# Half 1 of the last head group: granules 4 to 6 turned by VectorE and DMA instead of TensorE, and new instruction orders on all five engines

## The chip, the cores and the metric

The kernel runs on all 8 cores of one Trainium2 chip. The metric is the device time of the slowest core in microseconds (us). Each core has five engines with an instruction queue of its own: TensorE (PE in the profile, with its weight loads as PEld), VectorE (DVE), ScalarE (ACT), GpSimd (POOL) and SyncE (SP), which here only issues DMAs. A core takes one of the two sequences of the batch and 256 of its 1024 rows: 32 rows out of each block of 128.

## The reference, cut to what matters

One pre-norm attention layer with 16 heads of 128, followed by one linear layer on a second layer norm, its weight rounded to -1, 0 or 1. All in float32, D = 256, S = 1024.

```python
xn = layernorm(x)                                    # no affine
q = einsum('bsd,hed->bhse', xn, W_Q); k, v likewise
scores = where(causal, -1e9, einsum('bhse,bhme->bhsm', q, k) / sqrt(128))
z = einsum('bhsm,bhme->bhse', softmax(scores), v)
x = x + einsum('bhse,hde->bsd', z, W_O)
x = x + einsum('bsi,oi->bso', layernorm(layernorm(x)) * gamma + beta, ternary(weight)) + bias
```

## The kernel before, in words

Every matrix product is made of three passes over numbers split in a high and a low part (high by high, low weight by high, high weight by low), each part stored as fp32r. Whatever feeds TensorE is therefore split twice: ScalarE writes the high part with a copy, then VectorE or GpSimd writes the low part with a subtraction.

The 16 heads are worked in four groups of 4 (the last index of an item, 0 to 3). For each group a core makes:

- `q` (two pairs of heads) and `qk` (four pieces): the queries, and the queries times W_K, so that the scores can be taken against the normalised rows themselves;
- `s`, `max`, `exp`: the scores of a granule. A granule is 32 of the core's rows for 4 heads, so 128 partitions; granule g has 128(g+1) keys. Half 0 is granules 0 to 3 (up to 512 keys), half 1 is granules 4 to 7 (up to 1024). The scores of two granules fit in PSUM at a time;
- the turn: the probabilities must have keys on partitions. Either TensorE turns them (`t`, numbered by the table `TURNS`, up to four 128x128 blocks into a bank of the ring, split from there by ScalarE and VectorE), or VectorE turns blocks of 32x32 (`flip`, L989), SyncE issues 16 DMAs per half (`wave`, L477, four for each a) which bring the blocks to their partitions, ScalarE writes the high part (`hip`, L891) and GpSimd the low part (`lop`, L534), in chunks: 2 for half 0, 4 for half 1;
- `u` (half, kd): probabilities times normalised rows; `z` (pair): W_V times that; `o`: W_O times that.

In the kernel before TensorE turns half 0 of group 0 (`t` 0 to 2) and half 1 of group 3 (`t` 3 to 9); all other halves go by VectorE and DMA. Weights of a group are loaded by SyncE into one raw buffer for each of q, k, v and o (`load`), and split by `high` on ScalarE (L897) and `low` on GpSimd (L541); group 0 of v is split by GpSimd alone (`split`, L526 and L529).

Five tables written out by hand, TENSOR, SCALAR, VECTOR, GPSIMD and SYNC (L39 to L122), hold the order of the work on each engine; an engine runs its table strictly in order and waits at each item for what it needs. The waits that matter here:

```python
def project_q(pair, G, dst):          # L648
    part(HIGH, first=True)
    wait_split(pe, "q", G, pair)      # low part of the weights, from GpSimd
    part(LOW_WEIGHT)
```

A `u` of a half that goes by DMA waits for all `hip` of the half before its first pass and for all `lop` before its last pass (L739 to L752). A wave waits for all flips of its half and for the `u` of the group before that read the same buffer (L471 to L475). Results of TensorE that are not scores go through a ring of four PSUM banks: an item waits until VectorE has taken the item four places earlier (L816).

In the text an item is written as in the tables, so `u` 1 0 3 is half 1, kd 0, group 3.

Of the kernel before, what the change touches and what calls it, by code (L numbers as in the profile page):

```python
# [53 lines left out]
)  # L54
SCALAR = (
# [8 lines left out]
    ("u", 1, 0, 0), ("exp", 5, 1), ("hip", 0, 0, 1), ("exp", 4, 1), ("hip", 0, 1, 1), ("u", 1, 1, 0), ("qk", 3, 2),
    ("qk", 1, 2), ("qk", 2, 2), ("q", 1, 3), ("qk", 0, 2), ("high", "k", 3), ("zhi", 1, 0), ("high", "v", 1),
    ("exp", 0, 2), ("zhi", 0, 0), ("hip", 1, 3, 1), ("exp", 3, 2), ("exp", 2, 2), ("hip", 1, 1, 1), ("u", 0, 1, 1),
    ("exp", 1, 2), ("hip", 1, 2, 1), ("hip", 1, 0, 1), ("exp", 5, 2), ("exp", 7, 2), ("u", 0, 0, 1),
    ("high", "o", 1), ("q", 0, 3), ("exp", 6, 2), ("qk", 1, 3), ("qk", 2, 3), ("exp", 4, 2), ("hip", 0, 1, 2),
# [30 lines left out]
)  # L99
GPSIMD = (  # L100
    ("clear", 1), ("low", "q", 0, 1), ("low", "q", 0, 0), ("low", "k", 0, 1), ("xnh", 0), ("low", "k", 0, 0),
    ("rows", 1), ("rows", 2), ("rows", 3), ("xn", 0), ("xnh", 1), ("xn", 1), ("xnh", 3), ("low", "q", 1),
    ("low", "k", 1), ("xn", 3), ("xnh", 2), ("xn", 2), ("split", "v", 0), ("clear", 0), ("low", "o", 0),
    ("low", "q", 2), ("beta",), ("low", "k", 2), ("lop", 1, 2, 0), ("lop", 1, 3, 0), ("lop", 1, 0, 0),
    ("lop", 1, 1, 0), ("low", "q", 3), ("lop", 0, 0, 1), ("lop", 0, 1, 1), ("low", "k", 3), ("low", "v", 1),
    ("zlo", 0, 0), ("lop", 1, 3, 1), ("lop", 1, 1, 1), ("lop", 1, 0, 1), ("lop", 1, 2, 1), ("low", "o", 1),
    ("tern",), ("lop", 0, 1, 2), ("lop", 0, 0, 2), ("low", "v", 2), ("zlo", 1, 1), ("lop", 1, 3, 2),
    ("lop", 1, 2, 2), ("lop", 1, 1, 2), ("lop", 1, 0, 2), ("low", "o", 2), ("lop", 0, 0, 3), ("lop", 0, 1, 3),
    ("zlo", 0, 2), ("low", "v", 3), ("low", "o", 3), ("zlo", 1, 2), ("bias", 1), ("bias", 0),
# [1071 lines left out]
```

## Time and profile before

| what | us |
|---|---|
| profiled execution, its own time | 177.09 |
| its span on the slowest core (core 3) | 175.3 |
| spans of the eight cores | 174.2 to 175.3 |
| three timed runs: median | 194.74 |
| three timed runs: lowest and highest | 177.53, 195.01 |
| PE busy, share of the span | 167.9, 96% |
| DVE, ACT, POOL busy | 104.2, 98.9, 110.7 |

The span runs from the first to the last instruction of a core, and the execution's own time is 1.79 us longer. All durations below are those of this one profiled execution. Matmuls are pipelined and their ends are modelled, so how long a run of matmuls takes is read from the chain of waits or from start to start, and not from the duration of one.

### The profile page before, as it was taken

What the parts mean: (1) busy time and instruction counts of PE and PEld (TensorE: products, weight loads), DVE (VectorE), ACT (ScalarE), POOL (GpSimd) and SP (SyncE); (2) the same over time, 40 slices, a digit from 0 to 9 for tenths busy, and PEclk for the clock granted to TensorE, in tenths of its full rate; (3) what the DMA queues carried; (4) which work ended last, traced back from release to release, by engine and by line L of the source; (5) the groups of instructions that cost most, each with busy time, mean ns of one, the idle gap of its engine ahead of it and who ended that gap; (6) DMA issues with size and microseconds to landing.
All of it is one profiled execution on the core that took longest, in us unless ns stands there. A gap on an engine that the chain in (4) does not pass through costs nothing.

```text
span 175.3 us, 3104 instructions; the slowest of 8 cores (174.2 to 175.3 us)
## 1 busy us (share of the span) xinstructions
PE 167.9 (96%) x1120; PEld 154.6 (88%) x1120; DVE 104.2 (59%) x222; ACT 98.9 (56%) x184; POOL 110.7 (63%) x77
## 2 busy tenths in 40 slices
...
GB/s 125 265 310 246 92 0 165 169 111 208 181 197 166 263 122 82 182 215 140 184 73 105 125 60 13 209 209 195 114 107 108 129 0 25 99 0 0 4 0 60
DMA packets 9743, 22.18 MB, mean 127 GB/s; under 512 B 2304, under 2 KB 3328, under 8 KB 9728
## 3 DMA queue, kind: packets, MB, share of 16 engines
...
q14 instruction: 6, 0.05, 0.1%
...
## 4 chain that ended last, share of the span: by engine, by line
PE 86%; DVE 4%; DMA 4%; ACT 1%; SPq 1%; POOL 1%; issue 1%; DVEq 0%
PE ring L644 54%; PE scores L644 30%; DMA wq_raw<-in_stream 4%; PE ring L719 2%; DVE qk L1037 1%; POOL wq_s L541 1%; DVE shift L1015 1%; DVE stats L1005 1%; SPq L463 1%; DVE own_norm L1077 1%; DVE acc L1070 1%; PE ring L849 1%; SPq L338 0%; ACT wq_s L897 0%; ACT qT L951 0%
## 5 line engine op out<-in xcount | busy, mean ns | idle before, releaser
L644 PE MATMUL scores<-xT,qk 128*128 128x512 f32 (+3 forms) x288 | 55.1, 344 | 0.3 <-DVE qk L1037 0.3
L644 PE MATMUL ring<-pT,xn 128*128 128x512 f32 (+3 forms) x288 | 54.4, 344 | 0.0
L534 POOL TENSOR_TENSOR pT<-pT 128x1024 fp32r<-128x1024 f32 x18 | 43.0, 2410 | 16.4 <-ACT pT L891 16.3
L644 PEld LDWEIGHTS ring<-pT,xn 128*128 128x128 f32 x288 | 47.7, 188 | 6.3
L644 PEld LDWEIGHTS scores<-xT,qk 128*128 128x128 f32 x288 | 46.8, 189 | 5.5 <-DVE qk L1037 0.5
L883 ACT ACTIVATE turn<-scores,negmax 128x128 f32<-128x128 f32 (+7 forms) x32 | 23.6, 740 | 19.9 <-DVE negmax L976 19.7
L976 DVE CUSTOM_DVE_ANT_0 scores<-scores,mask 128x128 f32<-128x128 f32 (+7 forms) x32 | 24.4, 765 | 16.9 <-PE scores L644 16.6
L1037 DVE TENSOR_TENSOR uT<-ring,uT 128x512 fp32r<-128x512 f32 x16 | 11.0, 686 | 29.2 <-ACT uT L951 29.1
L951 ACT ACTIVATE uT<-ring 128x512 fp32r<-128x512 f32 x16 | 9.6, 598 | 24.9 <-PE ring L644 24.8
L989 DVE STREAM_TRANSPOSE turn<-turn 128x768 f32<-128x768 f32 (+7 forms) x24 | 18.4, 772 | 5.8 <-ACT turn L883 5.5
L891 ACT ACTIVATE pT<-pT 128x1024 fp32r<-128x1024 f32 x18 | 18.5, 1051 | 0.0
L644 PE MATMUL ring<-qT,wk_s 128*128 128x256 f32 x96 | 13.5, 287 | 0.8 <-POOL wk_s L541 0.8
L541 POOL TENSOR_TENSOR wq_s<-wq_raw,wq_s 128x1024 fp32r<-128x1024 f32 (+1 forms) x5 | 9.8, 1958 | 6.9 <-ACT wq_s L897 6.8
L541 POOL TENSOR_TENSOR wk_s<-wk_raw,wk_s 128x1024 fp32r<-128x1024 f32 (+1 forms) x5 | 9.8, 1960 | 6.1 <-ACT wk_s L897 6.1
L644 PE MATMUL ring<-ownT,wq_s 128*128 128x256 f32 x96 | 13.1, 286 | 0.5 <-POOL wq_s L541 0.5
L644 PEld LDWEIGHTS ring<-qT,wk_s 128*128 128x128 f32 x96 | 12.2, 190 | 1.0 <-POOL wk_s L541 1.0
L541 POOL TENSOR_TENSOR wv_s<-wv_raw,wv_s 128x1024 fp32r<-128x1024 f32 x3 | 7.6, 2525 | 8.6 <-ACT wv_s L897 8.4
L644 PEld LDWEIGHTS ring<-ownT,wq_s 128*128 128x128 f32 x96 | 12.0, 191 | 0.8 <-POOL wq_s L541 0.7
L644 PE MATMUL ring<-uT,wv_s 128*128 128x256 f32 x96 | 12.6, 284 | 0.0
L588 POOL TENSOR_TENSOR own_norm<-acc,small 128x256 f32<-128x256 f32 x2 | 1.6, 815 | 16.7 <-DVE small L1066 16.2
L644 PEld LDWEIGHTS ring<-uT,wv_s 128*128 128x128 f32 x96 | 11.9, 191 | 0.0
L1037 DVE TENSOR_TENSOR qk<-ring,qk 128x512 fp32r<-128x512 f32 x16 | 10.7, 682 | 0.4
...
## 6 DMA issues: line engine op xcount, KB each, us to landing
...
```

The costliest lines, as they stand in the source:

```text
L463: sp.dma_start(keys_raw[:, tiles, :], block_of(item, 2)).then_inc(x_in[p], 16)
L534: pool.tensor_tensor(chunk(half, LO, c), f32(chunk(half, LO, c)), f32(chunk(half, HI, c)), ALU.subtract).then_inc(plo_ready, 1)
L541: pool.tensor_tensor(lo, raw, f32(hi), ALU.subtract).then_inc(w_ready[which] if pair is None else w_half[which][pair], 1)
L644: mm = pe.matmul(dst, stationary(a), moving(m), start=(first and i == 0), stop=(last and i == len(kinds) - 1), skip_group_check=True)
L719: mm = pe.transpose(dst[:, at * P:(at + 1) * P], tile[:, j * P:(j + 1) * P], ident[:, :])
L849: mm = pe.matmul(dst[:, at:at + D], affine_r[:, a, x, kd:kd + 1].broadcast_to([P, P]), wf_s[:, kd, :], start=(at == 0 and i == 0), stop=(i ...
L883: act.activation(where, columns, ACT.Exp, bias=negmax[:, n % 2:n % 2 + 1], scale=-1.0, accum_out=rowsum[:, G, g:g + 1]).then_inc(probs_rea ...
L891: act.activation(chunk(half, HI, c), f32(chunk(half, LO, c)), ACT.Copy).then_inc(phi_ready, 1)
L951: ins = act.activation(hi, src, ACT.Copy, scale=1.0 if scale is None else scale)
L976: dve.tensor_tensor_reduce(out=tile, in0=tile, in1=mask[:, S - granule_end(g):S], scale=-1.0, scalar=FAR, op0=ALU.add, op1=ALU.min, accum_ ...
L989: dve.transpose(turned_probs(g), turned_probs(g)).then_inc(flip_ready, 1)
L1037: ins = dve.tensor_tensor(lo, src, f32(hi), ALU.subtract)
```

## The change

In group 3, granules 4, 5 and 6 of half 1 no longer go through TensorE: the items `t` 3, 4, 5, 6 and 7 are gone, and `flip` 5, 6, 4 of group 3, `wave` 1 a 3, `hip` 1 c 3 and `lop` 1 c 3 are new. Granule 7 is still turned by TensorE (`t` 8 and 9). A half that is turned both ways is called `mixed`. Its waves carry only the columns of granules 4 to 6 and the keys that these see, 7 blocks of 96 columns for each head, and its chunks are 2 instead of 4. The plain probabilities of granule 7 are put in the raw buffer of the q weights, which is free by then.

```diff
+    plain = {(g, i[2]) for i in TENSOR if i[0] == "t" for g, _, _ in TURNS[i[1]]}
+    def waved(half, G):
+        return [g for g in range(half * HALF, (half + 1) * HALF) if (g, G) not in plain]
+    def mixed(half, G):
+        return (half, G) in by_tensor and bool(waved(half, G))
...
+            if mixed(g // HALF, G):
+                which = "kq"[g - GRAN + 2]
+                return RAW[which].rearrange("p x y -> p (x y)")[:, 0:granule_end(g)]
...
+        def chunks(half, G):
+            return 2 if mixed(half, G) else CHUNKS[half]
+        def chunk(half, part, c, G):
+            n = HEADS // chunks(half, G)
+            tiles = pT[half][:, part, c * n:(c + 1) * n, :, :]
+            if mixed(half, G):
+                return tiles[:, :, 0:waved(half, G)[-1] + 1, 0:len(waved(half, G)) * Q]
+            return tiles
...
+                    if mixed(half, G):
+                        n, keys = len(waved(half, G)), waved(half, G)[-1] + 1
+                        for b in range(A):
+                            sp.dma_start(f32(pT[half][b * Q:(b + 1) * Q, LO, a, 0:keys, 0:n * Q]),
+                                         turn[half][a * Q:(a + 1) * Q, b, 0:keys, 0:n, :].rearrange("p j g i -> p j (g i)")
+                                         ).then_inc(wave_in[half][a], 16)
+                        continue
...
-                if not turned:
-                    pe.wait_ge(phi_ready, max(hip_no[half, c, G] for c in range(CHUNKS[half])))
+                if waved(half, G):
+                    pe.wait_ge(phi_ready, max(hip_no[half, c, G] for c in range(chunks(half, G))))
...
-    ("warm", 70), ("x", 4), ("warm", 7, 1), ("x", 0), ("q", 1, 0), ("q", 0, 0), ("qk", 3, 0), ("qk", 2, 0),
+    ("warm", 70), ("x", 4), ("warm", 13, 1), ("q", 0, 0), ("x", 1), ("q", 1, 0), ("x", 0), ("qk", 3, 0),
```

The five tables are written anew from the first item on. Besides the new items, these moves count below. At the start the q weights of pair 0 are loaded before the rows x 0, and VectorE splits the q weights of pair 1. In group 0 the granules are scored as 2, 5, 7, 6, 4, 3, 0, 1 and not 0, 2, 3, 5, 1, 6, 7, 4; `t` 0, `t` 2 and both `u` of half 0 come after `q` 1 2. `split` is now the o weights of group 0 and not the v weights. The rounding of the last weight (`tern`) goes from group 2 to group 3 on GpSimd, between `low` v 3 and `low` o 3.

On GpSimd, from the low parts of group 1 of q to those of group 2 (`low` q 2 is the second row with wq_s<-wq_raw). Before:

```order
L541 TENSOR_TENSOR wq_s<-wq_raw,wq_s 128x1024 [waits w_hi]
L541 TENSOR_TENSOR wk_s<-wk_raw,wk_s 128x1024 [waits w_hi]
L554 TENSOR_TENSOR xn<-keys_raw,xn 128x512 [waits xn_hi]
L550 TENSOR_TENSOR xn<-keys_raw,consts 128x512 [waits rows_by_gpsimd]
L554 TENSOR_TENSOR xn<-keys_raw,xn 128x512 [waits xn_hi]
L526 TENSOR_TENSOR wv_s<-wv_raw,consts 128x1024 [waits wv_in]
L529 TENSOR_TENSOR wv_s<-wv_raw,wv_s 128x1024 [waits pool_hi]
L597 MEMSET turn 128x4x3x32 [waits job_done]
L597 MEMSET turn 128x4x2x32
L597 MEMSET turn 128x4x32
L541 TENSOR_TENSOR wo_s<-wo_raw,wo_s 128x1024 [waits w_hi]
L541 TENSOR_TENSOR wq_s<-wq_raw,wq_s 128x1024 [waits w_hi]
```

The same piece now:

```order
L565 TENSOR_TENSOR wq_s<-wq_raw,wq_s 128x1024 [waits w_hi]
L565 TENSOR_TENSOR wk_s<-wk_raw,wk_s 128x1024 [waits w_hi]
L578 TENSOR_TENSOR xn<-keys_raw,xn 128x512 [waits xn_hi]
L574 TENSOR_TENSOR xn<-keys_raw,consts 128x512 [waits rows_by_gpsimd]
L578 TENSOR_TENSOR xn<-keys_raw,xn 128x512 [waits xn_hi]
L565 TENSOR_TENSOR wv_s<-wv_raw,wv_s 128x1024 [waits w_hi]
L550 TENSOR_TENSOR wo_s<-wo_raw,consts 128x1024 [waits wo_in]
L553 TENSOR_TENSOR wo_s<-wo_raw,wo_s 128x1024 [waits pool_hi]
L565 TENSOR_TENSOR wq_s<-wq_raw,wq_s 128x1024 [waits w_hi]
```

The three memsets have gone behind the last row; v and o have changed places as to who makes the high part.

On TensorE, the items around `q` 1 2 (the row ring<-ownT,wq_s), where wk_s rows are `qk` of group 1. Before, with the last row of `u` 0 0 0 ahead:

```order
L644 MATMUL ring<-pT,xn 128x4x32
L644 MATMUL ring<-qT,wk_s 128x256 x12
L644 MATMUL ring<-ownT,wq_s 128x256 x12
L644 MATMUL scores<-xT,qk 128x128 x6
L644 MATMUL scores<-xT,qk 128x512 x6
```

Now, from the last scores of group 0 on:

```order
L668 MATMUL scores<-xT,qk 128x128 x6
L668 MATMUL scores<-xT,qk 128x256 x6
L668 MATMUL ring<-qT,wk_s 128x256 x24
L668 MATMUL ring<-ownT,wq_s 128x256 x12
L743 MATMUL ring<-ident,turn 128x128 x7
L668 MATMUL scores<-xT,qk 128x512 x6
```

Before, 24 matmuls of `u` 0 stood ahead of `q` 1 2; now these and the seven transposes of `t` 0 and `t` 2 stand behind it.

On ScalarE, the last group, from the exponentials of the last granule on. Before:

```order
L883 ACTIVATE turn1,rowsum<-scores,negmax 128x768 [waits wave12_in,wave11_in,wave13_in,wave10_in,max_ready]
L951 ACTIVATE pT1<-ring 128x4x4x32 [waits job_done] x2
L921 ACTIVATE zT<-own_norm 128x512 [waits job_taken]
L897 ACTIVATE wv_s<-wv_raw 128x1024 [waits job_done,wv_in]
L951 ACTIVATE pT1<-ring 128x4x32 [waits job_done]
L951 ACTIVATE pT1<-ring 128x2x4x32
L951 ACTIVATE pT1<-ring 128x4x4x32 [waits job_done] x2
L897 ACTIVATE wk_s<-wo_raw 128x1024 [waits job_done,wo_in]
```

Now:

```order
L909 ACTIVATE wq_raw,rowsum<-scores,negmax 128x1024 [waits wave12_in,wave13_in,wave11_in,wq_ready,wave10_in,max_ready]
L947 ACTIVATE zT<-keys_raw 128x512 [waits job_taken]
L977 ACTIVATE pT1<-ring 128x4x4x32 [waits job_done]
L947 ACTIVATE zT<-own_norm 128x512 [waits job_taken]
L917 ACTIVATE pT1<-pT1 128x2x7x96 [waits wave13_in,wave12_in]
L977 ACTIVATE uT<-ring 128x4x128 [waits job_done]
L977 ACTIVATE pT1<-ring 128x4x4x32 [waits job_done]
L923 ACTIVATE wv_s<-wv_raw 128x1024 [waits job_done,wv_in]
L917 ACTIVATE pT1<-pT1 128x2x7x96 [waits wave11_in,wave10_in]
```

The two copies of 2x7x96 are the new `hip` 1 1 3 and `hip` 1 0 3; the second one stands ninth behind the exponentials, behind the high part of the v weights.

## Rows read from the trace of the kernel before

**Rows 1.** Busy time by stretch: us, PE, PEld, DVE, ACT, POOL, PEclk, DMA.

```profile
30.00:138.00 108.00, 108.00 (x675) 99.22 (x674) 64.10 (x122) 64.41 (x111) 75.35 (x40) 1.00 0.59 148
...
169.40:175.30 5.90, 2.05 (x10) 1.19 (x9) 3.28 (x11) 1.10 (x4) 0.90 (x2) 0.83 0.13 44
```

**Rows 2.** The chain that ended last, in order of time: start us, us, what.

```profile
34.94 9.57 PE ring L644 x72
...
116.48 2.87 PE ring L644 x24
...
129.40 4.57 PE scores L644 x24
133.97 4.63 PE ring L644 x24
...
141.48 1.43 PE ring L644 x12
142.90 0.87 PE ring L719 x8
...
145.20 1.20 PE ring L719 x11
```

**Rows 3.** GpSimd's and ScalarE's timeline, start of the kernel to 43 us.

```profile
9.70 0.63 ACT L897 ACTIVATE wq_s<-wq_raw 128x512 fp32r<-128x512 f32 x1 [0.70 <-DMA wq_raw<-in_stream]
...
14.20 1.28 POOL L541 TENSOR_TENSOR wk_s<-wk_raw,wk_s 128x512 fp32r<-128x512 f32 x1 [0.26 <-ACT wk_s L897]
15.61 3.35 POOL L560 TENSOR_SCALAR keys_raw<-keys_raw,rstd,shift 128x256 f32<-128x256 f32 x6
18.93 1.29 POOL L554 TENSOR_TENSOR xn<-keys_raw,xn 128x512 fp32r<-128x512 f32 x1
...
23.68 2.40 POOL L541 TENSOR_TENSOR wq_s<-wq_raw,wq_s 128x1024 fp32r<-128x1024 f32 x1
...
32.03 1.89 POOL L526 TENSOR_TENSOR wv_s<-wv_raw,consts 128x1024 fp32r<-128x1024 f32 x1
...
36.32 0.82 POOL L597 MEMSET turn<- 128x384 f32 x3
...
40.56 2.41 POOL L541 TENSOR_TENSOR wq_s<-wq_raw,wq_s 128x1024 fp32r<-128x1024 f32 x1 [1.03 <-ACT wq_s L897]
```

**Rows 4.** TensorE's timeline: `u` 0 0 0 and the two `qk` behind it.

```profile
39.56 2.02 PE L644 MATMUL ring<-pT,xn 128*128 128x512 f32 x12
41.42 1.64 PE L644 MATMUL ring<-qT,wk_s 128*128 128x256 f32 x12
```

**Rows 5.** Groups by shape: busy us, mean ns, idle before.

```profile
L534 POOL TENSOR_TENSOR pT<-pT 128x1024 fp32r<-128x1024 f32 x18 | 43.0, 2410 | 16.4 <-ACT pT L891 16.3
...
L1037 DVE TENSOR_TENSOR uT<-ring,uT 128x512 fp32r<-128x512 f32 x16 | 11.0, 686 | 29.2 <-ACT uT L951 29.1
...
L976 DVE CUSTOM_DVE_ANT_0 scores<-scores,mask 128x1024 f32<-128x1024 f32 x4 | 4.9, 1225 | 4.0 <-PE scores L644 4.0
...
L891 ACT ACTIVATE pT<-pT 128x1024 fp32r<-128x1024 f32 x18 | 18.5, 1051 | 0.0
L951 ACT ACTIVATE uT<-ring 128x512 fp32r<-128x512 f32 x16 | 9.6, 598 | 24.9 <-PE ring L644 24.8
...
L883 ACT ACTIVATION_READ_ACCUMULATOR turn<-scores,negmax 128x1 f32 x32 | 6.2, 193 | 0.0
...
L883 ACT ACTIVATE turn<-scores,negmax 128x1024 f32<-128x1024 f32 x4 | 4.5, 1119 | 8.8 <-DVE negmax L976 8.8
```

**Rows 6.** The line of the waves, L477, in 125 to 135 us and in 108 to 118 us.

```profile
L477 SPq DMA_DIRECT2D pT<-turn x16: 512/575/582, 125.3 to 134.5; - x16
...
DMA to landing us min/median/max: 2.3/2.4/2.7
```

**Rows 7.** DMA queue in 88 to 98 us and in 108 to 118.2 us: packets, MB, share of 16 engines.

```profile
q1 hardware_dynamic: 682, 0.94, 37.4%
...
q1 hardware_dynamic: 670, 1.84, 78.9%
```

More of the change, by code:

```diff
@@ L64 @@
[L64 to L68, printed above, removed]
@@ L69 @@
-    ("hip", 0, 0, 2), ("u", 1, 0, 1), ("qk", 0, 3), ("u", 1, 1, 1), ("qk", 3, 3), ("zhi", 0, 1), ("exp", 1, 3),
-    ("high", "v", 2), ("zhi", 1, 1), ("exp", 0, 3), ("u", 0, 1, 2), ("hip", 1, 3, 2), ("exp", 3, 3),
-    ("hip", 1, 2, 2), ("high", "o", 2), ("hip", 1, 1, 2), ("hip", 1, 0, 2), ("exp", 6, 3), ("exp", 2, 3),
[4 rows of a table removed]
+    ("std", 4), ("high", "q", 0, 0), ("std", 1), ("x", 4), ("std", 0), ("high", "q", 0, 1), ("q", 0, 0),
+    ("high", "k", 0, 1), ("x", 1), ("q", 1, 0), ("high", "k", 0, 0), ("std", 2), ("x", 0), ("qk", 3, 0), ("std", 3),
@@ new lines @@
+    ("qk", 2, 0), ("qk", 1, 0), ("qk", 0, 0), ("x", 2), ("x", 3), ("high", "v", 0), ("exp", 2, 0), ("high", "q", 1),
+    ("exp", 5, 0), ("high", "k", 1), ("t", 1, 0), ("exp", 7, 0), ("exp", 6, 0), ("q", 1, 1), ("exp", 4, 0),
+    ("exp", 3, 0), ("q", 0, 1), ("high", "q", 2), ("exp", 0, 0), ("qk", 2, 1), ("qk", 3, 1), ("exp", 1, 0),
+    ("qk", 1, 1), ("qk", 0, 1), ("high", "k", 2), ("q", 1, 2), ("t", 0, 0), ("t", 2, 0), ("hip", 1, 2, 0),
+    ("exp", 3, 1), ("hip", 1, 0, 0), ("u", 0, 0, 0), ("q", 0, 2), ("hip", 1, 1, 0), ("exp", 2, 1), ("exp", 1, 1),
@@ new lines @@
+    ("u", 0, 1, 0), ("exp", 0, 1), ("hip", 1, 3, 0), ("exp", 4, 1), ("high", "q", 3), ("exp", 6, 1), ("u", 1, 1, 0),
+    ("exp", 5, 1), ("hip", 0, 1, 1), ("exp", 7, 1), ("hip", 0, 0, 1), ("u", 1, 0, 0), ("qk", 1, 2), ("qk", 3, 2),
+    ("qk", 2, 2), ("qk", 0, 2), ("high", "k", 3), ("zhi", 1, 0), ("high", "v", 1), ("hip", 1, 2, 1), ("exp", 1, 2),
+    ("q", 1, 3), ("zhi", 0, 0), ("hip", 1, 0, 1), ("exp", 3, 2), ("hip", 1, 3, 1), ("q", 0, 3), ("u", 0, 1, 1),
+    ("exp", 0, 2), ("hip", 1, 1, 1), ("exp", 5, 2), ("exp", 7, 2), ("u", 1, 0, 1), ("exp", 4, 2), ("u", 0, 0, 1),
@@ new lines @@
+    ("exp", 2, 2), ("u", 1, 1, 1), ("qk", 0, 3), ("exp", 6, 2), ("high", "o", 1), ("qk", 2, 3), ("qk", 1, 3),
+    ("qk", 3, 3), ("hip", 0, 0, 2), ("hip", 0, 1, 2), ("zhi", 1, 1), ("exp", 2, 3), ("high", "v", 2), ("zhi", 0, 1),
+    ("hip", 1, 0, 2), ("exp", 3, 3), ("exp", 1, 3), ("hip", 1, 3, 2), ("exp", 0, 3), ("u", 0, 0, 2),
+    ("hip", 1, 2, 2), ("hip", 1, 1, 2), ("exp", 5, 3), ("exp", 6, 3), ("u", 0, 1, 2), ("u", 1, 1, 2), ("exp", 4, 3),
+    ("hip", 0, 1, 3), ("u", 1, 0, 2), ("hip", 0, 0, 3), ("high", "o", 2), ("exp", 7, 3), ("zhi", 1, 2), ("t", 8, 3),
@@ L76 @@
+    ("zhi", 0, 2), ("hip", 1, 1, 3), ("u", 0, 0, 3), ("t", 9, 3), ("high", "v", 3), ("hip", 1, 0, 3), ("u", 0, 1, 3),
+    ("high", "o", 3), ("u", 1, 0, 3), ("u", 1, 1, 3), ("zhi", 0, 3), ("zhi", 1, 3), ("xf", 1), ("std", 6), ("xf", 0),
+    ("std", 5),
 )
 VECTOR = (
-    ("stat", 4), ("stat", 0), ("rows", 4), ("rows", 0), ("stat", 2), ("x", 4), ("x", 0), ("mask",), ("q", 1, 0),
-    ("rstd", 2), ("stat", 1), ("q", 0, 0), ("rstd", 1), ("stat", 3), ("qk", 3, 0), ("qk", 2, 0), ("rstd", 3),
-    ("qk", 0, 0), ("qk", 1, 0), ("x", 1), ("max", 0, 0), ("x", 2), ("max", 2, 0), ("max", 3, 0), ("x", 3),
@@ L91 @@
-    ("inv", 2), ("u", 1, 0, 1), ("qk", 0, 3), ("u", 1, 1, 1), ("qk", 3, 3), ("z", 0, 1), ("max", 1, 3),
-    ("zlo", 0, 1), ("z", 1, 1), ("max", 0, 3), ("flip", 1, 3), ("flip", 0, 3), ("u", 0, 1, 2), ("max", 3, 3),
-    ("flip", 3, 3), ("o", 1), ("max", 6, 3), ("max", 2, 3), ("flip", 2, 3), ("u", 0, 0, 2), ("u", 1, 1, 2),
[5 rows of a table removed]
+    ("stat", 4), ("stat", 1), ("rows", 4), ("stat", 0), ("mask",), ("rstd", 1), ("x", 4), ("rstd", 0),
+    ("low", "q", 0, 1), ("q", 0, 0), ("stat", 2), ("x", 1), ("q", 1, 0), ("stat", 3), ("rstd", 2), ("x", 0),
@@ new lines @@
+    ("rstd", 3), ("qk", 3, 0), ("qk", 2, 0), ("qk", 1, 0), ("qk", 0, 0), ("x", 2), ("x", 3), ("max", 2, 0),
+    ("max", 5, 0), ("flip", 5, 0), ("max", 7, 0), ("t", 1, 0), ("max", 6, 0), ("flip", 7, 0), ("flip", 6, 0),
+    ("max", 4, 0), ("max", 3, 0), ("q", 1, 1), ("flip", 4, 0), ("max", 0, 0), ("q", 0, 1), ("max", 1, 0),
+    ("qk", 2, 1), ("qk", 3, 1), ("inv", 0), ("qk", 1, 1), ("qk", 0, 1), ("wabs",), ("q", 1, 2), ("t", 0, 0),
+    ("t", 2, 0), ("max", 3, 1), ("flip", 3, 1), ("u", 0, 0, 0), ("max", 2, 1), ("max", 1, 1), ("q", 0, 2),
@@ new lines @@
+    ("flip", 2, 1), ("flip", 1, 1), ("max", 0, 1), ("u", 0, 1, 0), ("flip", 0, 1), ("max", 4, 1), ("flip", 4, 1),
+    ("max", 6, 1), ("flip", 6, 1), ("u", 1, 1, 0), ("max", 5, 1), ("flip", 5, 1), ("max", 7, 1), ("flip", 7, 1),
+    ("inv", 1), ("u", 1, 0, 0), ("qk", 1, 2), ("qk", 3, 2), ("qk", 2, 2), ("qk", 0, 2), ("z", 1, 0), ("z", 0, 0),
+    ("max", 1, 2), ("zlo", 1, 0), ("max", 3, 2), ("q", 1, 3), ("zlo", 0, 0), ("flip", 1, 2), ("max", 0, 2),
+    ("q", 0, 3), ("u", 0, 1, 1), ("flip", 3, 2), ("max", 5, 2), ("flip", 0, 2), ("max", 7, 2), ("flip", 5, 2),
@@ L99 @@
 )
 GPSIMD = (
[L101 to L109, printed above, removed]
+    ("clear", 1), ("low", "q", 0, 0), ("rows", 1), ("rows", 0), ("low", "k", 0, 1), ("xnh", 1), ("low", "k", 0, 0),
@@ new lines @@
+    ("rows", 2), ("rows", 3), ("xn", 1), ("xnh", 0), ("xn", 0), ("xnh", 3), ("low", "q", 1), ("low", "k", 1),
+    ("xn", 3), ("xnh", 2), ("xn", 2), ("low", "v", 0), ("split", "o", 0), ("low", "q", 2), ("clear", 0),
+    ("low", "k", 2), ("lop", 1, 2, 0), ("lop", 1, 0, 0), ("lop", 1, 1, 0), ("beta",), ("lop", 1, 3, 0),
+    ("low", "q", 3), ("lop", 0, 1, 1), ("lop", 0, 0, 1), ("low", "k", 3), ("low", "v", 1), ("lop", 1, 2, 1),
+    ("lop", 1, 0, 1), ("lop", 1, 3, 1), ("lop", 1, 1, 1), ("low", "o", 1), ("lop", 0, 0, 2), ("lop", 0, 1, 2),
@@ L110 @@
+    ("lop", 1, 0, 2), ("lop", 1, 3, 2), ("lop", 1, 2, 2), ("lop", 1, 1, 2), ("low", "v", 2), ("zlo", 1, 1),
+    ("lop", 0, 1, 3), ("lop", 0, 0, 3), ("low", "o", 2), ("zlo", 1, 2), ("zlo", 0, 2), ("lop", 1, 1, 3),
+    ("lop", 1, 0, 3), ("low", "v", 3), ("tern",), ("low", "o", 3), ("zlo", 0, 3), ("bias", 1), ("bias", 0),
 )
 SYNC = (
-    ("x", 4), ("x", 0), ("load", "q", 0, 1), ("x", 2), ("load", "q", 0, 0), ("load", "k", 0, 1), ("pos",), ("x", 1),
+    ("x", 4), ("x", 1), ("load", "q", 0, 0), ("x", 0), ("pos",), ("load", "q", 0, 1), ("load", "k", 0, 1), ("x", 2),
@@ L113 @@
     ("load", "k", 0, 0), ("x", 3), ("load", "v", 0), ("load", "o", 0), ("load", "q", 1), ("load", "k", 1),
-    ("load", "q", 2), ("load", "k", 2), ("small",), ("load", "v", 1), ("wave", 1, 2, 0), ("wave", 1, 3, 0),
-    ("wave", 1, 0, 0), ("wave", 1, 1, 0), ("load", "q", 3), ("invout", 0), ("load", "k", 3), ("load", "o", 1),
-    ("wave", 0, 0, 1), ("wave", 0, 1, 1), ("wave", 0, 2, 1), ("wave", 0, 3, 1), ("invin", 0), ("invout", 1),
-    ("wave", 1, 3, 1), ("wave", 1, 1, 1), ("wave", 1, 2, 1), ("wave", 1, 0, 1), ("invin", 1), ("load", "v", 2),
@@ L118 @@
-    ("wave", 0, 3, 2), ("wave", 0, 0, 2), ("wave", 0, 2, 2), ("wave", 0, 1, 2), ("load", "o", 2), ("invout", 2),
-    ("wave", 1, 3, 2), ("wave", 1, 2, 2), ("wave", 1, 1, 2), ("wave", 1, 0, 2), ("invin", 2), ("load", "v", 3),
-    ("wave", 0, 3, 3), ("wave", 0, 0, 3), ("wave", 0, 1, 3), ("wave", 0, 2, 3), ("load", "o", 3), ("invout", 3),
-    ("invin", 3), ("out", 1), ("out", 0),
+    ("load", "q", 2), ("load", "k", 2), ("small",), ("load", "v", 1), ("wave", 1, 2, 0), ("wave", 1, 0, 0),
+    ("wave", 1, 1, 0), ("invout", 0), ("wave", 1, 3, 0), ("load", "q", 3), ("load", "k", 3), ("invin", 0),
@@ new lines @@
+    ("load", "o", 1), ("wave", 0, 3, 1), ("wave", 0, 0, 1), ("wave", 0, 2, 1), ("wave", 0, 1, 1), ("wave", 1, 2, 1),
+    ("wave", 1, 0, 1), ("wave", 1, 3, 1), ("wave", 1, 1, 1), ("invout", 1), ("load", "v", 2), ("invin", 1),
+    ("wave", 0, 0, 2), ("wave", 0, 3, 2), ("wave", 0, 1, 2), ("wave", 0, 2, 2), ("wave", 1, 0, 2), ("wave", 1, 3, 2),
+    ("wave", 1, 2, 2), ("wave", 1, 1, 2), ("invout", 2), ("load", "o", 2), ("invin", 2), ("wave", 0, 2, 3),
+    ("wave", 0, 3, 3), ("wave", 0, 0, 3), ("wave", 0, 1, 3), ("load", "v", 3), ("wave", 1, 3, 3), ("wave", 1, 2, 3),
@@ L122 @@
+    ("wave", 1, 0, 3), ("wave", 1, 1, 3), ("load", "o", 3), ("invout", 3), ("invin", 3), ("out", 1), ("out", 0),
 )
@@ L193, in waves @@
     def waves(half, G):
-        return sum((half, g) not in by_tensor for g in range(G + 1))
+        return sum(bool(waved(half, g)) for g in range(G + 1))
     def needs_shift(p):
@@ L377, in turned_probs @@
             return turn[g // HALF][:, :, 0:g + 1, g % HALF, :]
-        def chunk(half, part, c):
-            n = HEADS // CHUNKS[half]
-            return pT[half][:, part, c * n:(c + 1) * n, :, :]
+        def chunks(half, G):
[6 more added lines that the diff above has]
+            return tiles
         def score_tile(g, G):
@@ L470, in _ @@
                     half, a, G = item[1:]
-                    sp.wait_ge(flip_ready, max(flip_no[g, G] for g in range(half * HALF, (half + 1) * HALF)))
+                    sp.wait_ge(flip_ready, max(flip_no[g, G] for g in waved(half, G)))
                     if G > 0:
@@ L533, in low_probs @@
                 pool.wait_ge(phi_ready, hip_no[half, c, G])
[L534 removed]
+                pool.tensor_tensor(chunk(half, LO, c, G), f32(chunk(half, LO, c, G)), f32(chunk(half, HI, c, G)),
                                    ALU.subtract).then_inc(plo_ready, 1)
```

43 lines of the change are left out of this document (17 added, 26 removed), and 41 rows, old and new, of tables (SCALAR, TENSOR, VECTOR).

## The prediction

> **What bounds the kernel now.** I read the page first, then busy time by stretch, then the chain of waits, then the timelines of the engines around the edits. TensorE bounds it: from 30 to 138 us it is busy for 108.00 of 108.00 us at the full clock (2.4 GHz) [rows 1], and in this stretch the chain never leaves it, one row of TensorE ending where the next begins [rows 2]. So time is won only by taking work off TensorE, and any new wait of TensorE is paid in full, since nothing behind it has slack to give back. What idle time it has lies at the start and in the last 6 us, where the clock is 0.83 [rows 1]; that tail is left as it was. A busier VectorE, ScalarE, GpSimd or DMA costs nothing until TensorE waits for it. That is what I looked for: I laid the new orders out engine by engine with the durations of the rows, and compared when each thing is ready with when TensorE comes to it.
>
> **What leaves TensorE.** 18 of the 26 transposes of the last group. In the chain eight take 0.87 us and eleven take 1.20 us [rows 2], so 0.109 us each: 18 x 0.109 = 1.97 us less. The evictions that go with them on ScalarE and VectorE lay beside TensorE's work and free no time.
>
> **The new wait near 40 us.** `q` 1 2 needs the low weights from GpSimd for its second pass. Before, this was just in time: `low` q 2 ended at 40.56 + 2.41 = 42.97 [rows 3], and the 72 matmuls that end with `q` 1 2 ended at 34.94 + 9.57 = 44.51 [rows 2]. Now 24 matmuls of `u` and seven transposes have moved behind it. A `u` of half 0 takes 41.42 - 39.56 = 1.86 us from start to start [rows 4]; 2 x 1.86 + 7 x 0.109 = 4.48 us. With the same start TensorE would be done with `q` 1 2 at 44.51 - 4.48 = 40.0 us.
>
> GpSimd isn't 4.5 us earlier. It loses only the 1.03 us for which it waited and the 0.82 us of the memsets that moved behind [rows 3]; splitting o instead of v costs it the same two pieces. With the same start that is 42.97 - 1.85 = 41.1 us. The start is a little later, though. ScalarE gets the second half of the q weights at about 10 us as before (it is the fifth 256 KB load in both orders; its row starts at 9.70 [rows 3]), and has more to do between that and the high part of the last half of k; GpSimd ends its low part at 16.1 by my sum and not at 14.20 + 1.28 = 15.48 [rows 3]. From there: rows 2 and 3 (two thirds of 3.35), four pieces of xn (23.68 - 18.93 = 4.75), 0.6 of waiting for the high part of q 1, which now stands behind the first exponentials, then the same chain of 15 us. That gives 41.5; I take it, with 40.3 to 42.5 as ends (0.6 earlier than the same start would give, since VectorE has taken one low part over, and 1 us later). From `low` q 2 on, two thirds of `q` are left, 0.96 of 1.43 us [rows 2]: 42.5 against 40.0. **This costs 2.5 us** (1.3 to 3.5), and it holds whatever TensorE does before: if its own start is better, it waits longer for GpSimd, by 2 us and more. What is queued behind is all of TensorE.
>
> **The last group.** Count from the end of `u` 1 0 2. TensorE then has `o` 1 (2.87), `s` 7 (about 2.7 of the 4.57 of two granules), `z` twice (1.43 each), `t` 8, `u` 0 0 3 (1.86), `t` 9, `u` 0 1 3 and half an `o` (1.43) [rows 2, 4]: with 0.44 for each `t` it comes to `u` 1 0 3 at 14.5. The waves can start at 0, as `u` 1 0 2 is the last reader of their buffer. 16 issues at 0.575 and 2.4 to land [rows 6] put the last half at 11.6. ScalarE is the later one. `s` 7 ends at 5.6; max 1.23, exponential 1.12 and its sum 0.19 bring it to 8.2. Behind that stand two `zhi`, two evictions, the eviction of `u` 0 0 3 (0.6 each), a high part of v (1.05) and both `hip`: 1344 columns instead of 1024, so 1.38 each [rows 5]. 8.2 + 5 x 0.6 + 1.05 + 2 x 1.38 = 15.0, with the steps between engines 15.2. So **0.7 us** of waiting. GpSimd's last `lop` takes 2.41 x 1344/1024 = 3.16 us [rows 5] and ends at 18.4; TensorE wants it after two of three passes (two thirds of 4.63 [rows 2]) at 18.3: **0.1 us**. At the end `z` 0 3 now follows `u` 1 1 3 directly, without the half `o` that covered its eviction: 0.60 on ScalarE and 0.69 on VectorE [rows 5] against 1.2 us of passes that do not need it, with the steps **0.3 us**. GpSimd then has `low` v 3, the rounding and `low` o 3 to do and is done at 27.8, where `o` 1 3 comes at 29.2: hidden, with 1.4 us to spare.
>
> The unknown in it is the wave. Its rows are runs of 384 bytes, 224 of them in a DMA and 14 on each of 16 engines, where the old ones were 32 rows of 4 KB or 2 KB. No data packet that small is in the trace. By its rows a packet costs by its bytes: 458 of 2 KB (the rest are the ends of the DMAs) took 37.4% of 16 engines for 10 us, 0.131 us each, and 449 of 4 KB 78.9% of 10.2 us, 0.287 each [rows 7]. So 384 bytes lie between 0.025 us (by bytes) and 0.131 us (as much as 2 KB). I take 0.025, as the two rows leave no fixed share. 14 x 0.025 = 0.35 us is under the 0.575 of an issue. Up to 0.053 a packet the landing still comes before ScalarE is free at 13.8.
>
> The Trainium skill speaks against it: "DMA: Bandwidth & Descriptors", Specifications, says that transfers of less than 512 B make the DMA read, modify and write. Were the time of a byte doubled by that (an estimate), a packet would take 0.05 us, and the sum would not change, as that is still under 0.053. The same page, Why small descriptors are slow (HBM only), says that transfers from SBUF to SBUF do not suffer so; by that 0.025 would stand. No run so far shows which.
>
> **The sum.** 177.09 - 1.97 + 2.5 + 0.7 + 0.1 + 0.3 = 178.7 us. It is made against the profiled execution's own time. The median of the three runs shown, 194.74, lies 17.7 us above that, their lowest, 177.53, 0.4 above; the change is read against the profiled one. A fall of the clock in a new gap of 2.5 us isn't in the sum: the only stretch with a lower clock is the last, where 0.83 over 5.9 us [rows 1] is about 2 us at 1.2 GHz, so up to 1 us of work lost.
>
> **Rivals.**
> 1. GpSimd is there in time, and only the last group waits: 177.09 - 1.97 + 1.1 = 176.2; with no wait at all 175.1. For it: the start is the part of the sum with the most steps, and TensorE's start may be later too. Against: then the loss shows at the start instead. Chance 0.24, of which 0.04 for under 173.5 by gains at the start that I don't see.
> 2. The small packets are slow, and the waves come late (slower). It decides from 0.053 us a packet. At 0.08, halfway between its bounds, 16 x 14 x 0.08 = 17.9 + 2.0 to land + 1.38 = 21.3 and not 15.2: 6.1 us more, 184.8; at 0.131 it is 17.5 more, 196.2. For it: no transfer of this kind is in the trace. Against: time goes by bytes there [rows 7]. Chance 0.10.
> 3. The same picture with larger waits: the clock falls in the gap, or the score tiles, whose large granules now come first, make TensorE wait too: 180.7 to 182.5. Chance 0.08.
>
> **How the numbers follow.** The forecast itself has 0.58, with 177.0 to 180.6 as its own range from the ends of its terms. 8 in 10 lie between 175.8, which takes in most of rival 1, and 182.0, which takes in rival 3. A measurement of this kernel can tell about 2%, 3.5 us, from no change: faster than 173.5 has 0.04, within 173.5 to 180.6 0.58 + 0.20 = 0.78, slower 0.10 + 0.08 = 0.18.
>
> **What would show it.** TensorE idle for 2 to 3 us near 40 us, put down to GpSimd and wq_s; one wait of under 1 us before `u` 1 0 3, put down to ScalarE and pT; 18 transposes fewer; waves of the last group issued every 0.6 us and landed in under 3. If TensorE runs through `q` 1 2 without a gap, the second step is wrong, and if the waves land in 4 us and more, the third.

## The result, and the profile after

| | before | after |
|---|---|---|
| median of 6 runs each, us | 177.45 | 179.64 |
| lowest and highest | 176.75, 195.01 | 178.99, 180.16 |
| profiled execution, its own time | 177.09 | 178.99 |
| spans of its eight cores | 174.2 to 175.3 | 174.7 to 177.2 |

The ratio is 1.0137, 95% interval 1.0111 to 1.0164: the change makes the kernel 1.4% slower. Two of the six runs of before, near 195 us, were disturbed and are not in the ratio.

First the cores of the changed kernel, its slowest (4) and a quick one (5) among them: span and mean granted clock of TensorE.

```profile
core 4: 177.2 us, clock 0.990
core 5: 174.8 us, clock 1.000
```

The eight cores fall into two kinds: cores 0, 2, 3 and 4 with 0.990 and 176.5 us or more, and cores 1, 5, 6 and 7 with 0.993 or more and at most 175.4. Next the chain of waits of core 4 (start us, us, what), which answers to [rows 2]:

```profile
22.67 2.36 POOL wq_s L565
...
33.47 1.86 POOL wo_s L550
...
35.39 2.41 POOL wo_s L553
37.80 2.33 POOL wq_s L565
40.14 0.04 issue
40.18 1.66 PE ring L668 x8
41.84 1.49 PE ring L743 x7
43.34 1.81 PE scores L668 x6
...
149.39 3.35 PE ring L668 x24
152.74 0.40 issue
153.13 15.82 PE ring L668 x96
```

Before, the chain ran through TensorE from 34.94 to 44.51 without a break. Now it comes out of GpSimd at 40.14: both pieces of `split` o and then `low` q 2, one behind the other. The same places in the chain of core 5:

```profile
37.62 2.33 POOL wq_s L565
...
39.99 1.22 PE ring L668 x8
41.21 0.76 PE ring L743 x7
41.97 1.39 PE scores L668 x6
...
147.61 18.91 PE ring L668 x120
```

It leaves GpSimd in the same way, but does the eight matmuls, seven transposes and six score matmuls behind in 3.37 us where core 4 needs 4.96, **1.59 us** more. TensorE's timeline on core 4 shows its first scores of the dense part and then the wait itself, in brackets (idle before, and its releaser):

```profile
18.58 1.65 PE L668 MATMUL scores<-xT,qk 128*128 128x384 f32 x8
...
37.61 0.64 PE L668 MATMUL ring<-ownT,wq_s 128*128 128x256 f32 x4
40.18 1.66 PE L668 MATMUL ring<-ownT,wq_s 128*128 128x256 f32 x8 [1.94 <-POOL wq_s L565]
```

The same on core 5:

```profile
18.34 1.91 PE L668 MATMUL scores<-xT,qk 128*128 128x384 f32 x9
...
41.05 0.93 PE L743 MATMUL ring<-ident,turn 128*128 128x128 f32 x7
```

All eight cores have it, at 1.9 or 2.0 us. What differs is the clock. Busy time by stretch, core 4 and then core 5: us, PE, PEld, DVE, ACT, POOL, PEclk, DMA.

```profile
38.20:40.20 2.00, 0.07 (x2) 0.02 (x1) 1.62 (x3) 1.15 (x2) 1.93 (x1) 1.00 0.93 244
40.20:41.20 1.00, 1.00 (x6) 1.00 (x7) 0.00 (x0) 0.00 (x0) 0.00 (x0) 0.76 0.99 234
41.20:42.20 1.00, 1.00 (x6) 1.00 (x6) 0.00 (x0) 0.32 (x1) 0.00 (x0) 0.50 0.95 217
...
43.20:44.20 1.00, 1.00 (x4) 0.81 (x4) 0.72 (x3) 0.83 (x2) 0.80 (x4) 0.53 0.07 12
44.20:48.00 3.80, 3.80 (x26) 3.50 (x26) 1.97 (x4) 2.75 (x5) 3.80 (x3) 1.00 0.81 184
```

```profile
38.20:40.20 2.00, 0.21 (x1) 0.21 (x2) 1.44 (x3) 0.96 (x2) 1.74 (x1) 1.00 0.89 205
40.20:41.20 1.00, 1.00 (x10) 1.00 (x10) 0.00 (x0) 0.00 (x0) 0.00 (x0) 1.00 1.03 242
```

On core 4 the granted clock is 1.00 during the wait, then 0.50, which is 1.2 GHz, from within the first microsecond of work behind it until about 44.2; on core 5 it stays at 2.4 GHz. In 36 to 48 us cores 0, 2, 3 and 4 have 0.86 and the other four 1.00. The Trainium skill describes such a case in "TensorE: Matmul & The Clock Gate", HAM oscillation — how this bites in real kernels: a wait for data between stretches of matmuls can drop the clock, so that the next stretch starts cold. Core 4 agrees in the main, with 0.50 behind a wait of 1.94 us, though its first half microsecond of work still ran at the full clock (0.76 in 40.20 to 41.20); core 5, with a wait of 1.93 us, shows that the clock need not fall. In the six runs the slowest core was always one with a mean clock of 0.990 or less (such cores took 176.5 to 178.4 us, those at 0.993 or more 174.1 to 176.4), and it was not always the same core.

In the last group, the line of the waves of half 1 (ns min/median/max and first and last start), which answers to [rows 6], and the DMA queue in 142 to 148.5 us, which answers to [rows 7]:

```profile
L496 SPq DMA_DIRECT2D pT<-turn x16: 585/608/797, 138.1 to 148.3; - x16
...
DMA to landing us min/median/max: 2.1/2.2/3.3
```

```profile
q1 hardware_dynamic: 2358, 0.84, 60.5%
```

60.5% of 16 engines for 6.5 us is 62.9 us; over the 0.84 MB in runs of 384 bytes (some 2190 packets, the rest being the ends of the DMAs) that is 0.029 us each. ScalarE's two `hip` of the half, on the same core:

```profile
147.93 1.32 ACT L917 ACTIVATE pT<-pT 128x1344 fp32r<-128x1344 f32 x1
...
150.09 1.07 ACT L923 ACTIVATE wv_s<-wv_raw 128x1024 fp32r<-128x1024 f32 x1
151.71 1.33 ACT L917 ACTIVATE pT<-pT 128x1344 fp32r<-128x1344 f32 x1 [0.54 <-DMA pT<-turn]
```

The second waits 0.54 us for a wave, not for ScalarE's own queue. Core 4 is the worst of the eight in this: cores 1 and 6 wait 0.28 and 0.36 us for the wave, and on the other five the wave was there when ScalarE came to it.

TensorE's 24 matmuls of `z` in the last group, on core 3 before and on core 5 after:

```profile
160.88 3.04 PE L644 MATMUL ring<-uT,wv_s 128*128 128x256 f32 x24
```

```profile
160.13 3.51 PE L668 MATMUL ring<-uT,wv_s 128*128 128x256 f32 x24
```

They take 0.47 us longer. The matmuls of `z` 0 3 come slower until the evictions of `u` 1 1 3 have ended, at 161.65 on core 5.

**The ledger.** Two more rows of the kernel before are wanted for it, from TensorE's timeline and from the chain of its core 3:

```profile
19.03 0.44 PE L644 MATMUL scores<-xT,qk 128*128 128x128 f32 x2 [0.31 <-DVE qk L1037]
```

```profile
146.41 20.39 PE ring L644 x132
```

From TensorE's first scores of the dense part (19.03 us on core 3 before, 18.58 on core 4 after) to the end of its long run of matmuls in the last group (146.41 + 20.39 = 166.80 before, 153.13 + 15.82 = 168.95 after) it is 147.77 us before and 150.37 after: 2.6 more. The transposes take 1.97 off; the wait near 40 us adds 2.2, the clock behind it 1.5 to 1.6, the last group 1.05. Another 0.2 goes off because the stretch does not hold quite the same work: before, the four transposes of the rows `x` 3 lie in it (0.44 us in the chain) and two score matmuls of 128 columns (0.12 each) lie ahead of it; after, `x` 3 lies ahead of it and all score matmuls in it. With that the sum closes. The start gives 0.45 and what follows that run 0.26, so that the spans differ by 1.9. (2.2 is the 1.94 of idle time and 0.26 more for the eight matmuls behind it, which take 1.22 us on core 5 where 0.12 each makes 0.96; e1 below confirms it.)

### The profile page after: what moved, and what is told of

It is laid out like the page before. It is cut to its first block, busy times and chain, and to the rows that moved or that the text cites. A ratio compares the mean times of both kernels' runs of the same rounds, so it can differ in the third digit from the quotient of the medians.

```text
span 177.2 us, 3076 instructions; the slowest of 8 cores (174.7 to 177.2 us)
## 1 busy us (share of the span) xinstructions
PE 168.6 (95%) x1103; PEld 154.5 (87%) x1103; DVE 104.2 (59%) x219; ACT 98.9 (56%) x180; POOL 117.8 (66%) x80
## 4 chain that ended last, share of the span: by engine, by line
PE 79%; POOL 14%; DVE 4%; issue 1%; ACT 0%; POOLq 0%; DVEq 0%
PE ring L668 50%; PE scores L668 22%; PE scores L884 4%; POOL xn L578 3%; POOL wq_s L565 3%; POOL xn L574 2%; PE ring L743 1%; POOL wo_s L553 1%; POOL wk_s L565 1%; POOL wv_s L565 1%; POOL keys_raw L584 1%; POOL wo_s L550 1%; DVE stats L1031 1%; DVE qT L1065 1%; DVE own_norm L1103 1%
## 5 line engine op out<-in xcount | busy, mean ns | idle before, releaser
L558 POOL TENSOR_TENSOR pT<-pT 128x1024 fp32r<-128x1024 f32 (+1 forms) x20 | 49.9, 2510 | 15.6 <-ACT pT L917 15.6
L668 PE MATMUL scores<-xT,qk 128*128 128x512 f32 (+3 forms) x288 | 55.8, 345 | 0.0
L909 ACT ACTIVATE turn<-scores,negmax 128x384 f32<-128x384 f32 (+7 forms) x31 | 22.5, 727 | 22.7 <-DVE negmax L1002 22.6
L1002 DVE CUSTOM_DVE_ANT_0 scores<-scores,mask 128x384 f32<-128x384 f32 (+7 forms) x32 | 24.4, 761 | 16.4 <-PE scores L668 16.2
L1015 DVE STREAM_TRANSPOSE turn<-turn 128x768 f32<-128x768 f32 (+7 forms) x27 | 21.3, 795 | 10.3 <-ACT turn L909 10.0
L917 ACT ACTIVATE pT<-pT 128x1024 fp32r<-128x1024 f32 (+1 forms) x20 | 21.5, 1079 | 1.8 <-DMA pT<-turn 1.8
L565 POOL TENSOR_TENSOR wo_s<-wo_raw,wo_s 128x1024 fp32r<-128x1024 f32 x2 | 4.8, 2410 | 19.8 <-ACT wo_s L923 19.8
L668 PE MATMUL ring<-ownT,wq_s 128*128 128x256 f32 x96 | 13.7, 292 | 1.9 <-POOL wq_s L565 1.9
L977 ACT ACTIVATE qk<-ring 128x512 fp32r<-128x512 f32 x16 | 9.2, 596 | 3.8 <-PE ring L668 3.2
L565 POOL TENSOR_TENSOR wq_s<-wq_raw,wq_s 128x1024 fp32r<-128x1024 f32 (+1 forms) x4 | 8.4, 2109 | 3.9 <-ACT wq_s L923 3.9
```

The lines of the kernel that those rows point to most:

```text
L558: pool.tensor_tensor(chunk(half, LO, c, G), f32(chunk(half, LO, c, G)), f32(chunk(half, HI, c, G)), ALU.subtract).then_inc(plo_ready, 1)
L565: pool.tensor_tensor(lo, raw, f32(hi), ALU.subtract).then_inc(w_ready[which] if pair is None else w_half[which][pair], 1)
L668: mm = pe.matmul(dst, stationary(a), moving(m), start=(first and i == 0), stop=(last and i == len(kinds) - 1), skip_group_check=True)
L909: act.activation(where, columns, ACT.Exp, bias=negmax[:, n % 2:n % 2 + 1], scale=-1.0, accum_out=rowsum[:, G, g:g + 1]).then_inc(probs_rea ...
L917: act.activation(chunk(half, HI, c, G), f32(chunk(half, LO, c, G)), ACT.Copy).then_inc(phi_ready, 1)
L977: ins = act.activation(hi, src, ACT.Copy, scale=1.0 if scale is None else scale)
```

## The experiments

The theories, each run being measured against the kernel before on its own chip: the wait of `q` 1 2 for `low` q 2, and the clock that falls in it, make the loss (Theory A in the texts of e1, e2 and e4); against it, that the last group or the kernel's other new orders make it. In the texts of e3 and e5 the letter A stands for other theories, on the last group.

**e1: `low` q 2 ahead of `split` o 0 on GpSimd.** Nothing else is changed; TensorE comes to the o weights of group 0 only at 106.52 us.

```diff
-    ("xn", 3), ("xnh", 2), ("xn", 2), ("low", "v", 0), ("split", "o", 0), ("low", "q", 2), ("clear", 0),
+    ("xn", 3), ("xnh", 2), ("xn", 2), ("low", "v", 0), ("low", "q", 2), ("split", "o", 0), ("clear", 0),
```

> The changed kernel with one item moved on GpSimd: low q 2 ahead of split o 0. Theory A (the wait near 40 us costs its own 1.9 us, and the fall of the clock behind it about 1.9 us more on the cores that have it): no wait of TensorE for wq_s, clock 1.00 from 38 to 46 us on all cores, spans 173 to 174, time near 175.8, so 3.8 below the changed kernel's 179.6 and 1.6 below the kernel before. Theory B (GpSimd is short of time anyway, so the later split o 0, clear 0 and low k 2 make TensorE wait elsewhere): another wait of 1 to 2 us shows between 40 and 70 us and the time stays at 178 to 179.6.

Measured: 175.9 us (10 runs) against 176.95, ratio 0.9946 (0.9919 to 0.9974). One item moved by one place turns the 1.4% of loss into a gain of 0.5%, so Theory B, a new wait elsewhere, falls. GpSimd's timeline, and below it TensorE's (core 6):

```profile
35.64 2.41 POOL L565 TENSOR_TENSOR wq_s<-wq_raw,wq_s 128x1024 fp32r<-128x1024 f32 x1 [1.74 <-ACT wq_s L923]
38.01 1.90 POOL L550 TENSOR_TENSOR wo_s<-wo_raw,consts 128x1024 fp32r<-128x1024 f32 x1
```

```profile
18.99 1.29 PE L668 MATMUL scores<-xT,qk 128*128 128x384 f32 x6
...
38.04 1.60 PE L668 MATMUL ring<-ownT,wq_s 128*128 128x256 f32 x12
39.48 0.93 PE L743 MATMUL ring<-ident,turn 128*128 128x128 f32 x7
```

`low` q 2 is done at 38.05, and the twelve matmuls of `q` 1 2 run through. From the first scores (18.99 here) to the transposes it is 20.49 us; on core 5 of the changed kernel, whose clock didn't fall, 41.05 - 18.34 = 22.71. So the wait without the clock costs 2.2 us. The granted clock of 36 to 48 us is 1.00 on all eight cores. What is left in the last group shows in the chain (start us, us, what):

```profile
149.41 0.18 issue
149.60 15.84 PE ring L668 x96
```

**e2: the wait stays, filled with 32 matmuls whose results nobody reads.**

```diff
-    ("qk", 3, 1), ("qk", 1, 1), ("qk", 0, 1), ("q", 1, 2), ...
+    ("qk", 3, 1), ("qk", 1, 1), ("qk", 0, 1), ("warm", 32, 3), ("q", 1, 2), ...
```

> The changed kernel with 32 bf16 matmuls of no use put on TensorE ahead of q 1 2, about 1.8 us, as long as the wait. GpSimd's low q 2 ends when it did, so q 1 2 ends no earlier. Theory A: TensorE does not stand still, the clock stays at 1.00 from 38 to 46 us on every core, and the slowest core comes down to the level of the cores without a fall, 174.7 to 175.4: time near 177.4, 2.2 below the changed kernel. Theory C (the fall has nothing to do with the wait, it comes by chance or by the load of the die): the same spread of spans, 174.7 to 177.5, and 179.6.

Measured: 177.77 us (177.46 to 177.99), ratio 1.005 (1.0033 to 1.0066). TensorE's timeline on core 6 and the chain behind `low` q 2:

```profile
38.10 1.96 PE L884 MATMUL scores<-ident_b 128*128 128x128 bf16 x32
39.87 2.04 PE L668 MATMUL ring<-ownT,wq_s 128*128 128x256 f32 x12
```

```profile
38.30 2.35 POOL wq_s L565
...
40.69 1.22 PE ring L668 x8
41.90 0.77 PE ring L743 x7
42.67 1.40 PE scores L668 x6
```

GpSimd still sets when `q` 1 2 goes on, at 40.69, but the three steps behind it take 3.39 us as on core 5, and the clock of 36 to 48 us is 1.00 on all cores. The ratio falls by 0.0087, 1.5 us: what the clock cost, where Theory A had 1.9. From here to e1 it is another 1.9 us by the medians, near the 2.2 that the traces give for the wait. Theory C, a fall of the clock by chance or by load, had 179.6 and falls as the cause here.

**e3: e1, and 18 transposes more in the last group.** They turn a block of granule 7 again into a place that the next transpose writes over, so the output does not change.

```diff
+                    for _ in range(18 if (k, G) == (8, LAST) else 0):
+                        pe.transpose(dst[:, 0:P], plain_probs(g, G)[:, 0:P], ident[:, :])
```

> As e1, and t 8 3 turns the first block of granule 7 18 times more, so TensorE has as many transposes in the last group as before the change. Theory A (each transpose is 0.109 us of TensorE and nothing hides it): 1.97 us above e1. Theory D (the waves and ScalarE set when u 1 0 3 starts, so that part of the 18 transposes only fills the wait of 0.4 us ahead of it): 1.4 to 1.6 above e1.

Measured: 177.45 us, ratio 1.0026 (1.0012 to 1.004), 1.55 above e1. The chain:

```profile
143.72 2.00 PE ring L742 x18
...
148.69 18.92 PE ring L668 x120
```

The 18 take 2.00 us, 0.111 each, as [rows 2] had it. They give back some 0.45, so Theory D held and this text's Theory A, 1.97 with nothing hidden, missed: with `u` 1 0 3 two microseconds later the waves are there, and the 120 matmuls take 18.92 us without a break, where e1's took 3.35 + 0.18 + 15.84 = 19.37.

**e4: `t` 0 and `t` 2 ahead of `q` 1 2** on TensorE, ScalarE and VectorE of the changed kernel (GpSimd as in the change), so that 0.8 us of useful work fills a part of the wait.

```diff
-    ("qk", 3, 1), ("qk", 1, 1), ("qk", 0, 1), ("q", 1, 2), ("t", 0, 0), ("t", 2, 0), ("s", 3, 1), ...
+    ("qk", 3, 1), ("qk", 1, 1), ("qk", 0, 1), ("t", 0, 0), ("t", 2, 0), ("q", 1, 2), ("s", 3, 1), ...
```

> The changed kernel with t 0 and t 2 of group 0 put ahead of q 1 2 on TensorE, ScalarE and VectorE: 0.77 us of work go into the wait, which shrinks from 1.9 to about 1.2 us. Theory A: at least 0.8 us faster; if the shorter wait no longer lets the clock fall, 2.2 to 2.7 faster, 177. Theory C: 0.8 faster, 178.8, with the same spread of clocks over the cores.

Measured: 177.15 us, ratio 1.0006 (0.9979 to 1.0034), some 2.3 us under the change by the ratios. TensorE's timeline on its slowest core:

```profile
41.36 1.22 PE L668 MATMUL ring<-ownT,wq_s 128*128 128x256 f32 x8 [0.78 <-POOL wq_s L565]
```

The wait is 0.78 us, and in 36 to 48 us the clock is 1.00 on all cores. More than the 0.8 us of filled time went, as the clock's part went too. The eight matmuls take 1.22 us at the full clock here as well, so the 0.26 us comes behind this shorter wait too.

**e5: e1 with the last group's waves earlier**, and **e6: e1 once more** on the same chip. The four waves go ahead of `load` v 3 on SyncE, and the second `hip` ahead of the high part of the v weights on ScalarE.

```diff
-    ("zhi", 0, 2), ("hip", 1, 1, 3), ("u", 0, 0, 3), ("t", 9, 3), ("high", "v", 3), ("hip", 1, 0, 3), ("u", 0, 1, 3),
+    ("zhi", 0, 2), ("hip", 1, 1, 3), ("u", 0, 0, 3), ("t", 9, 3), ("hip", 1, 0, 3), ("high", "v", 3), ("u", 0, 1, 3),
...
-    ("wave", 0, 3, 3), ("wave", 0, 0, 3), ("wave", 0, 1, 3), ("load", "v", 3), ("wave", 1, 3, 3), ("wave", 1, 2, 3),
-    ("wave", 1, 0, 3), ("wave", 1, 1, 3), ("load", "o", 3), ...
+    ("wave", 0, 3, 3), ("wave", 0, 0, 3), ("wave", 0, 1, 3), ("wave", 1, 3, 3), ("wave", 1, 2, 3), ("wave", 1, 0, 3),
+    ("wave", 1, 1, 3), ("load", "v", 3), ("load", "o", 3), ...
```

> The kernel of e1_low_first with the four waves of half 1's last group issued ahead of `load` v 3 (0.58 us on SP), and `hip` 1 0 3 ahead of `high` v 3 on ScalarE. In e1_low_first `hip` 1 0 3 waited 0.35 us for the last wave's DMA and ended at 149.41 to 149.5, and TensorE then waited 0.18 us ahead of `u` 1 0 3. Theory A (what is left of the tail's price is TensorE waiting for that wave's landing): `hip` 1 0 3 starts about 0.6 us earlier, the idle 0.18 us ahead of `u` 1 0 3 goes, and the time falls by 0.1 to 0.5 us against e1_low_first in this call. Theory E (the tail is bound by TensorE's own work, and the matmuls of `u` 1 0 3 only look long because 0.5 us of waiting for `z` 0 3 stands among them): no change within 0.1 us. Theory F (`high` v 3, now about 1.8 us later, makes the output rows' projections wait): 0.3 to 1.0 us above e1_low_first.

> The kernel of e1_low_first once more, as the measure of e5_waves_first on the same chip: 0.992 to 0.997 of before by every theory; if Theory B (the chip of the earlier call favoured it) held, 1.000 or more.

Measured against 177.08 us of before: e5 175.41 us, ratio 0.990 (0.9878 to 0.9922); e6 175.84 us, 0.9924 (0.99 to 0.9948). e1's gain holds on a second chip job. The 0.43 us between the two medians is what Theory A had, though the two intervals overlap. The chains of core 4, e6 and then e5, fit that it comes from the wait ahead of `u` 1 0 3:

```profile
149.41 0.68 issue
150.09 15.82 PE ring L668 x96
```

```profile
145.44 18.93 PE ring L668 x120
```

e6 waits there, for 0.02 to 0.68 us, on four of eight cores; e5 on one, its slowest (7), for 0.12 us. The later high part of v makes nobody wait (Theory F falls). 18.9 us without that wait is still 0.4 above the 18.52 that these 120 matmuls take by the kernel before (20.39 us for 132, less 1.87 for twelve); it is the 0.47 of `z`. e5 is the fastest version of this study, 1.0% under before and some 2.3% under the change.

## Why the prediction missed

It forecast 178.7 us, and gave 0.78 to a time too near to before to be told from it. The time, 179.64, is in the range and within the 2%, but six runs put it 1.1 to 1.6% above before: the kernel is slower, and the prediction gave slower by over 2% 0.18 and had no case for a smaller loss that shows. By its own steps:

- **TensorE bounds it, and any new wait is paid in full: right.** Taking the one wait out (e1) moved the whole execution by 3.7 us, the 2.2 of the wait and the 1.5 of its clock.
- **18 transposes for 1.97 us: right**, 2.00 us in e3.
- **The wait near 40 us, 2.5 us: right in place, cause and nearly in size.** It is 2.2 us (1.94 idle). GpSimd was 1.4 us earlier than forecast (40.13 and not 41.5) and TensorE 0.8 earlier (38.24, where 40.0 less the 0.96 of the remaining passes was forecast). `low` q 1 started at 22.67, where the sum had 16.1 + 2.2 + 4.75 + 0.6 = 23.7: the 0.6 of waiting for the high part of q 1 didn't come, and the rest came 0.4 earlier. The other 0.4 is a slip in the sum: the chain from there to the end of `low` q 2 took 42.97 less 23.68 = 19.29 us before [rows 3] and is 1.85 shorter now, so that from 23.7 it ends at 41.1 and not at 41.5. The terms as written make a wait of 2.1 us and a sum of 178.3. Rival 1, GpSimd in time, falls for the change; e1 is that rival made true, at 175.9 us where it said 176.2.
- **The clock: the step that failed.** "A fall of the clock in a new gap of 2.5 us isn't in the sum", and its size was put at "up to 1 us". It is 1.5 to 1.6 us, on about half of the cores, and the slowest core counts: in every one of the six runs that was one with a mean clock of 0.990 or less. The size had been read from the last 6 us of before, where little work stands behind the gaps (PE busy for 2.05 of 5.90 us [rows 1]); here the work behind the gap is dense, and nearly half of some 3.5 us is lost. Rival 3 had the mechanism, but with a chance of 0.08 and from 180.7 us up. With 1.5 us in the sum it would have been 180.2, 1.8% above before.
- **The last group, 1.1 us: right in sum on core 4** (1.05: 3.35 + 0.40 + 15.82 against 18.52), **wrong in its main cause.** The 0.7 us ahead of `u` 1 0 3 were put on ScalarE. There ScalarE was free at 151.2, and the last wave landed at 151.6: 13.8 us behind `u` 1 0 2 (137.8) and not 11.6. The waves began 0.35 us late, behind `load` v 3, the last began 10.1 us after the first, and it took 3.3 to land. (The 11.6 holds an issue too many: a landing is counted from the start of its issue, so 15 x 0.575 + 2.4 = 11.0 was due.) TensorE waited 0.40 us and lost about 0.25 more behind the wait. On cores 1 and 6 it waited 0.13 and 0.19 us, and on the other five not at all (18.91 to 19.13 us for the 120 matmuls), so most cores never had the 0.7. The other 0.4, forecast as 0.3 for `z` 0 3 and 0.1 for the last `lop`, is the 0.47 of `z`; the last `lop` (3.10 us, forecast 3.16) leaves nothing that shows.
- **Small packets at 0.025 us: right**, 0.029, near to what their bytes make and far under 0.053; rival 2 falls. The Trainium skill says in "DMA: Bandwidth & Descriptors", Why small descriptors are slow (HBM only), that transfers inside SBUF don't suffer from being small; the 0.029 us for 384 bytes agrees.
- **Not in the sum:** the start, which gained 0.45 us between the two slowest cores, and 0.26 behind the last group. With the 0.2 of `x` 3 in the ledger they hid more than half of the missing clock, and so the profiled execution came out only 0.3 us off.

That the other new orders cost nothing more was not tried one by one, but the ledger of e1 leaves them nothing: its stretch from 18.99 to 149.60 + 15.84 = 165.44 is 146.45 us, 1.32 under before, and 1.97 and 0.2 off with 0.85 (19.37 less 18.52) on for the last group make just that.
